# Decay attention of a four-layer kernel: GpSimd negates the row maxima, and the next scores wait for the maxima themselves

**Profiler page.** How to read it: one execution, slowest core, us unless ns; L and a number is a source line. 1 busy time by engine, 2 the same in 40 slices (tenths; PEclk the granted TensorE clock), 3 DMA queues, 4 the chain that set the end, 5 groups by cost and what they waited for, 6 DMA issues and landing times.

```text
span 7980.3 us, 106515 instructions
## 1 busy us (share of the span) xinstructions
PE 6837.9 (86%) x36960; PEld 4034.1 (51%) x36960; DVE 4910.7 (62%) x11072; ACT 4080.9 (51%) x9454; POOL 1501.7 (19%) x884
## 2 busy tenths in 40 slices
PE   7888888889887888888888888889888997888888
PEld 4545545545544545555454555545555554444455
DVE  5556556556556787777777777754555444444455
ACT  4445435435436676766667676543344333333444
POOL 0000000000003353633335363400000000000000
PEclk9999999999998988998998899889999998999899
DMA  1000000000001010100101010010000005456655
GB/s 61 4 4 6 4 3 7 3 3 6 4 6 61 24 37 27 31 29 26 29 26 38 27 33 29 26 52 9 6 6 6 9 6 145 113 130 139 140 139 121
DMA packets 214064, 314.22 MB, mean 39 GB/s; under 512 B 10112, under 2 KB 143360, under 8 KB 211712
## 3 DMA queue, kind: packets, MB, share of 16 engines
q1 hardware_dynamic: 213520, 307.19, 14.9%
HBM read 205.17 MB, written 102.50 MB: 39 GB/s over the span
## 4 chain that ended last, share of the span: by engine, by line
PE 71%; DVE 13%; ACT 8%; issue 4%; DMA 3%; DVEq 0%; SPq 0%; another core or an unknown queue 0%; ACTq 0%
PE psum L608 13%; PE psum L1390 11%; PE psum L1054 8%; PE psum L820 7%; PE psum L788 6%; PE psum L1376 5%; PE psum L809 5%; PE psum L1067 4%; PE psum L1892 3%; ACT arena L921 3%; PE psum L768 2%; DMA x_sb<-x_mid 2%; DVE arena L872 2%; ACT arena L908 2%; PE psum L1795 1%
## 5 line engine op out<-in xcount | busy, mean ns | idle before, releaser
L921 ACT ACTIVATE arena<-arena 128x512 f32<-128x512 f32 (+3 forms) x2304 | 1390.6, 609 | 100.6 <-DVE arena L872 72.5
L1474 POOL TENSOR_TENSOR arena<-arena 128x1024 f32<-128x1024 f32 x512 | 1221.1, 2388 | 1104.3 <-DVE arena L1530 1098.6
L1530 DVE TENSOR_TENSOR_SCAN arena<-arena,psum 128x512 f32<-128x512 f32 x960 | 1161.0, 1217 | 84.7 <-PE psum L1376 23.5
L820 PE MATMUL psum<-const,arena 128*128 128x128 f32 x6912 | 1023.1, 288 | 91.4 <-ACT arena L908 77.6
L1390 PE MATMUL psum<-arena,const 128*128 128x512 f32 x2048 | 1048.8, 605 | 0.0
L820 PEld LDWEIGHTS psum<-const,arena 128*128 128x128 f32 x6912 | 772.8, 145 | 438.3 <-ACT arena L921 253.0
L1376 PEld LDWEIGHTS psum<-const,arena 128*128 128x128 f32 x3840 | 506.5, 148 | 601.5 <-issue 545.6
L788 PE MATMUL psum<-arena 32*128 32x512 f32 (+6 forms) x4608 | 631.1, 553 | 173.5 <-DVE arena L872 106.7
L872 DVE CUSTOM_DVE_ANT_0 arena<-psum,edge 128x512 f32<-128x512 f32 (+3 forms) x1280 | 606.6, 527 | 224.2 <-PE psum L788 223.7
L608 PE MATMUL psum<-arena 128*128 128x512 f32 (+6 forms) x1552 | 652.2, 568 | 89.9 <-SPq L342 34.8
L1376 PE MATMUL psum<-const,arena 128*128 128x128 f32 x3840 | 605.5, 286 | 109.8 <-ACT arena L1447 109.8
(11 more groups left out here) (195 smaller groups left out, 8639.1 us busy)
## 6 DMA issues: line engine op xcount, KB each, us to landing
arena<-bc_mid SPq DMA_DIRECT2D x272, 256.0 KB, 3.3
rel_mid<-arena SPq DMA_DIRECT2D x32, 1026.0 KB, 15.1
arena<-rel_mid SPq DMA_DIRECT2D x32, 1024.0 KB, 5.7
rel_mid<-arena SPq DMA_DIRECT2D x32, 770.0 KB, 12.0
arena<-rel_mid SPq DMA_DIRECT2D x32, 768.0 KB, 4.6
rel_mid<-arena SPq DMA_DIRECT2D x32, 514.0 KB, 10.1
arena<-rel_mid SPq DMA_DIRECT2D x32, 512.0 KB, 5.1
x_sb<-x_mid SPq DMA_DIRECT2D x27, 512.0 KB, 3.9
```

The source lines that it names most:

```text
L820: last = nc.tensor.transpose(ring_bank(s)[:, kb * P:(kb + 1) * P], at.t[:, (n - 1) % 2, e, kb * P:(kb + 1) * P], ident)
L921: nc.scalar.activation(strip, strip, ACT.Exp, scale=1.0 if at.mode == "decay" else -1.0, bias=at.nmx[:, 4 * (n % 2) + e:4 * (n % 2) + e + ...
L1474: nc.gpsimd.tensor_tensor(sc.hc[:, k % 4], sc.hs[:, k % 3], sc.c_all[:, k // 2 % 4].rearrange("p (o s) -> p o s", o=1).to_broadcast([P, NH ...
L1530: nc.vector.tensor_tensor_scan(sc.hs[:, k % 3, e], sc.da[:, q % 6], addend, 0.0, ALU.mult, ALU.add).then_inc(scan_done, 1)
```

**Old kernel.**

- profiled execution, its own time: 7982.13 us
- its span in the trace: 7980.3 us
- PE busy: 6837.9 us (86%)
- PEld (weight loads) busy: 4034.1 us (51%)
- DVE busy: 4910.7 us (62%)
- ACT busy: 4080.9 us (51%)
- POOL busy: 1501.7 us (19%)
- the chain that ended last: PE 71%, DVE 13%, ACT 8%, issue 4%, DMA 3%

**Reference program.**

```python
def _L0_attn_ref(x, W_q, W_k, W_v, W_o, W_down_kv, W_up_k, W_up_v):
    H = 16; HD = D // H; LAMBDA_DECAY = 0.01
    q = x @ W_q
    k = x @ W_k
    v = x @ W_v
    latent_kv = (k + v) @ W_down_kv
    k_rec = (latent_kv @ W_up_k).reshape(b, s, H, HD).transpose(0, 2, 1, 3)
    v_rec = (latent_kv @ W_up_v).reshape(b, s, H, HD).transpose(0, 2, 1, 3)
    qh = q.reshape(b, s, H, HD).transpose(0, 2, 1, 3)
    scores = jnp.einsum('bhqd,bhkd->bhqk', qh, k_rec) / math.sqrt(d)
    t = jnp.arange(s, dtype=jnp.float32)
    decay = jnp.exp(-LAMBDA_DECAY * jnp.abs(t[:, None] - t[None, :]))
    scores = scores * decay[None, None, :, :]
    attn = jax.nn.softmax(scores, axis=-1)
    out = jnp.einsum('bhqk,bhkd->bhqd', attn, v_rec)
    out = out.transpose(0, 2, 1, 3).reshape(b, s, d)
    return out @ W_o
```

**Change tried.** VectorE's negation is gone, with its waits on VectorE's own earlier steps. The pass over the scores counts a new semaphore, `max_found`, by one for each head. TensorE's next scores and the start of the output projection wait for that one. GpSimd waits for each pair of maxima and writes the negated pair, and counts `max_ready`, for which exp still waits. GpSimd's broadcast copies are interleaved with these negations. Two waits keep buffers safe: GpSimd waits for the exps of quad n-2 before it overwrites their negated maxima, and VectorE waits for GpSimd's negations of quad n-2 before it overwrites those maxima.

```diff
@@ semaphores
+        max_found = sem("max_found")
@@ quads_tensor
                     if n:
-                        nc.tensor.wait_ge(max_ready, 4 * n)
+                        nc.tensor.wait_ge(max_found if at.mode == "decay" else max_ready, 4 * n)
...
                 if n == at.quads:
-                    nc.tensor.wait_ge(max_ready, 4 * at.quads)
+                    nc.tensor.wait_ge(max_found if at.mode == "decay" else max_ready, 4 * at.quads)
@@ quads_vector
+                    if at.mode == "decay" and n >= 2:
+                        nc.vector.wait_ge(max_ready, 4 * n - 4)
                     for e in range(4):
...
                         if at.mode == "decay":
-                            v.step(nc.vector.tensor_tensor_reduce(
+                            nc.vector.tensor_tensor_reduce(
                                 at.t[:, n % 2, e, 0:kw], bank(e)[:, 0:kw], factor, 1.0, -LOWEST, op, ALU.max,
-                                at.mx[:, c:c + 1]))
-                            if e >= 2:
-
-                                nc.vector.wait_ge(dve_step, v.count - (e == 2))
-                                two = slice(4 * (n % 2) + 2 * (e - 2), 4 * (n % 2) + 2 * (e - 1))
-                                nc.vector.tensor_scalar(at.nmx[:, two], at.mx[:, two], -1.0, None, ALU.mult
-                                                        ).then_inc(max_ready, 2)
+                                at.mx[:, c:c + 1]).then_inc(max_found, 1)
@@ new, called once in each decay attention in place of the loop over inverse_gpsimd
+        def decay_gpsimd(at):
+
+            for n in range(at.quads):
+                if n >= 2:
+                    nc.gpsimd.wait_ge(exp_ready, 4 * (n - 1))
+                for half in range(2):
+                    nc.gpsimd.wait_ge(max_found, 4 * n + 2 * half + 2)
+                    two = slice(4 * (n % 2) + 2 * half, 4 * (n % 2) + 2 * half + 2)
+                    nc.gpsimd.tensor_scalar(at.nmx[:, two], at.mx[:, two], -1.0, None, ALU.mult).then_inc(max_ready, 2)
+                if n >= NI and n % NI == 0:
+                    inverse_gpsimd(at, n // NI - 1)
+            inverse_gpsimd(at, at.groups - 1)
@@ block0
                 quads_gpsimd(A.at)
-                for g in range(A.at.groups):
-                    inverse_gpsimd(A.at, g)
+                decay_gpsimd(A.at)
```

**After the run.** The kernel needs nearly the same time, 0.21% less.

The kernel after takes 7965.05 us, the median of 14 runs (7962.29 to 7968.85), against 7982.29 us before in the same measurement, also over 14 runs. The ratio is 0.9979, with a 95% interval from 0.9971 to 0.9987: 17.2 us less, 0.21%. A second measurement of the same two kernels gave 7968.45 us over 11 runs against 7981.16 us over 15, a ratio of 0.9984 (0.9975 to 0.9993), 12.7 us less. Each interval holds the other measurement.

What follows compares the result with a forecast made beforehand. TensorE was taken to bound most steps within a decay attention; early steps (0.75 us) and late copies (0.6 us) gave about 1.35 us per attention, about 11 us for eight, hence 7971 us, range 7961 to 7980 us.

Steps and rivals of the forecast that it cites:

- Both terms of the sum: Per decay attention: three early steps after TensorE's first waits, 0.75 us, and late VectorE copies every fourth quad, 0.6 us.
- the bound of 0.2%: Whole kernel: chance 0.15 of faster by over 0.2%, 0.80 within 0.2%, 0.05 slower by over 0.2%.
- TensorE bounds the settled steps, and taking the negation away buys almost nothing in those.: Settled steps: the chain stays on TensorE, 4.07 us without a gap, so 0.17 us off VectorE gains almost nothing.
- Every fourth step VectorE's copies are late; 0.2 us, three times.: Every fourth quad, late VectorE copies hold up the value products; 0.2 us gained each, three times per attention, 0.6 us.
- Three early steps gain 0.25 us each.: Attention start: scores wait for VectorE's last negation; removing the wait's tail gains 0.25 us in three steps, 0.75 us.
- GpSimd's negation should not delay exp.: The first maxima are found one VectorE pass before their old negation, leaving room for slower GpSimd; the second are needed later.
- The strongest way to the other side: Slow GpSimd makes exp 0.25 us later in each of 128 quads; ScalarE delays the transposes; about 8014 us.

**Why the prediction was right, and where its sum was off.**

I forecast 7971 us, 11 us less than before, in a range from 7961 to 7980 us. The two measurements gave 7965 and 7968 us. The direction and the range held, and so did the main of the mechanism: the gain came at the start of an attention and in every fourth step. Both terms of the sum were too small, and the clock, which the sum left out, took back 1.8 us of what was missing. That the total came out as near as it did is in part luck. The first measurement, 0.21%, lies just past the bound of 0.2% that I gave a chance of 0.15, the second, 0.16%, within it.

**The main cause.** The trace of the kernel after is 13.2 us shorter than the one before, and the stage, the eight decay attentions, each taken from VectorE's first pass to the first output product, is 13.55 us shorter by itself (559.0 us in all against 572.6). An attention has 16 steps, one for four heads and 128 queries. The change did two things there, and neither gives much alone. It took the negation out of VectorE's queue, and it let the next scores start as soon as the last pass is done. With the release alone the kernel took 7979.91 us against 7980.94, and the stage 569.9 us against 572.6; with the negation on GpSimd alone 7985.19 us, and the stage 571.3 us. With both, the stage took 559.0 us. The thirteen steps that follow the first two, which the clock does not disturb, say it most cleanly: 444.1 us before, 443.4 with the release alone, 442.7 with the negation on GpSimd alone, 433.6 with both. In the settled part two limits lay just above TensorE's own 4.07 us per step. One was VectorE's load: it was busy for 33.6 us between 90 and 125 us of the trace, and in every fourth step the negation behind the last pass, with a reciprocal on top, delayed its copies and with them the value products, so that the step took 4.36 us. With the release alone that step was still 4.36 us. The other was the loop of passes, negation and scores, which took 4.14 us by itself, as the first steps show when the clock is held up. With the negation on GpSimd alone the long step was gone, but the loop took about 4.16 us in every step, as the scores started 0.42 us after the last pass had ended. With both changes the loop takes 3.80 us and the copies are in time, so TensorE is the limit, at 4.07 us in each of these steps.

**"TensorE bounds the settled steps, and taking the negation away buys almost nothing in those."** It held for the steps that it meant. Counted from transposes to transposes, a full step took 4.07 us before and after, and a step with the extra transposition of the reciprocals 4.81 us before and 4.80 after. The starts of VectorE's passes do move (4.14 to 4.07 us, and 4.74 to 4.81), but that is only where VectorE stands within TensorE's step.

**"Every fourth step VectorE's copies are late; 0.2 us, three times."** The place was right, and 0.2 us was right for the copies, but the step loses more. The transposes were 4.36 us apart before and are 4.07 us apart after: 0.29 us, three times, 0.88 us per attention where I had 0.6. TensorE in such a step before, and the one that answers to it after:

```profile
110.36 2.06 PE L820 MATMUL psum<-const,arena 128*128 128x128 f32 x16
112.43 1.14 PE L788 MATMUL psum<-arena 32*128 32x512 f32 x8
```

```profile
110.17 2.06 PE L821 MATMUL psum<-const,arena 128*128 128x128 f32 x16
112.16 1.14 PE L789 MATMUL psum<-arena 32*128 32x512 f32 x8
```

The value products follow at 113.72 us before and at 113.23 after. From the scores to the value products it is 1.29 us before and 1.07 after, 0.22 us for the copies. The trace prints only 0.15 us of idle time for it, because groups that follow each other without a stall overlap by 0.07 us in this view. From the transposes to the scores it is 2.07 us before and 1.99 after: the scores, too, were released some 0.08 us late, by the loop of 4.14 us. I had put that wait at nothing; as the scores still touch the transposes, no idle time is printed for it. Mending it alone moves it: with the release alone the scores were in time, and the value products stood idle for 0.23 us where they had for 0.15, in a step of 4.36 us as before.

**"Three early steps gain 0.25 us each."** This term was too small as well. Of the 16 waits that I counted with 29.8 us in all, eight are the wait of 3.1 us behind the first scores, which make up 24.9 us, and the other eight are 0.4 to 0.8 us long; the count of three steps was right. With 20 transposes, whose result nobody reads, put into TensorE's first wait in both kernels, so that the clock stays up, the first two steps take 8.28 us together before and 7.60 after, and the third 4.14 and 3.80: 0.34 us for each, 1.03 us per attention where I had 0.75. The end of the wait gives 0.27 of it: the scores started 0.33 us after the end of the last pass's readout (59.48 to 59.81 us in the trace) and start 0.06 us after it now (60.08 to 60.14). I had estimated 0.25. The other 0.07 us I had left out: the negation of the first pair stood between the third and the fourth pass and moved their starts from 0.61 to 0.68 us apart. With the release alone, and the clock high, the first two steps take 7.85 us. So the sum for one attention should have been 1.9 us, not 1.35, and the eight about 15.2 us; the two kernels with the filled wait differ by 15.3 us in the stage.

**The clock, which the prediction left out.** TensorE waits about 3 us for VectorE at the start of each attention. In the kernel before the granted clock falls after that wait from 1.00 to 0.50, which is the lower of the two levels, 1.2 GHz, and the first two steps take 8.73 us in seven attentions and 9.67 in the first, in place of 8.28. With the 20 transposes put into the wait the clock does not fall in any of the sixteen attentions of the two filled kernels, so the fall comes from the wait. After the change the same wait is 2.8 us and the fall comes in five of the eight attentions, with 8.39 to 9.75 us, and not in the other three, with 7.60. In the sum the change gains 3.7 us in these steps where 5.5 would be gained at a steady clock. That is 1.8 us given back, and it brings 15.3 us down to the 13.5 of the traces.

**"GpSimd's negation should not delay exp."** It held. The first quad before, by the timeline, from the readout of the second head's maximum to exp:

```profile
58.11 0.08 DVE L862 DVE_READ_ACCUMULATOR2_ANT arena<- 128x1 f32 x1
...
58.72 0.16 DVE L869 TENSOR_SCALAR arena<-arena 128x2 f32<-128x2 f32 x1
...
58.91 0.72 ACT L921 ACTIVATE arena<-arena 128x512 f32<-128x512 f32 x1 [2.60 <-DVE arena L869]
```

and after:

```profile
58.78 0.08 DVE L865 DVE_READ_ACCUMULATOR2_ANT arena<- 128x1 f32 x1
...
59.05 0.22 POOL L948 TENSOR_SCALAR arena<-arena 128x2 f32<-128x2 f32 x1 [28.39 <-DVE arena L865]
59.30 0.72 ACT L918 ACTIVATE arena<-arena 128x512 f32<-128x512 f32 x1 [2.30 <-POOL arena L948]
```

exp came 0.80 us after the readout began, and comes 0.52 us after it now. On VectorE the negation of the first pair stood behind a pass that it did not need. GpSimd takes 0.21 us for it, against 0.17 on VectorE, and starts 0.19 us after the readout has ended (58.86 to 59.05). The Trainium skill, in "Perfetto Trace Analysis", section "GPSIMD Engine Instruction", advises against trusting a GpSimd span by itself and prefers the distance between the starts of consecutive instructions. The nearest to that in this trace is the distance to the exp that waits for it. The trace agrees: 0.25 us lie between the start of the negation and the start of exp, and the span is 0.22 of them.

**The strongest way to the other side** was that GpSimd wakes so late that exp, and so every one of 128 steps, comes 0.25 us later, for 8014 us. It did not come: ScalarE's waits for the negation fell from 28.1 to 22.2 us. What comes near it is the kernel in which the scores wait for GpSimd too, and there a settled step took 4.16 us, 0.09 more than TensorE needs.

**What stays open.** The first measurement gave 17.2 us, the second 12.7, and both traces of the kernel after differ from the trace before by 10.5 to 13.2 us. The stage accounts for 13.5 in both. The intervals of the two measurements, some 10 to 23 and 6 to 20 us, hold each other's value and the 13.5 us, so nothing needs a second cause; they do not exclude one either. The code after the last attention, which is the same in all of these kernels, took from 5782.8 to 5792.0 us in their traces, and this spread of some us was not followed further. In the steps with the extra transposition TensorE still stands idle for 0.09 us after it (105.02 to 105.10 us in the trace after), which no run looked into.

**What to carry to other kernels.**

When a small instruction sits between a producer and the release of its next input, ask separately what it costs the engine's queue and what it costs the release. If both limits lie just above the third, removing one gives next to nothing (0.7 or 1.5 us here), and removing both gives the whole (10.5 us). Size a term by the distance between the starts of the same group in the chain, in a step that has the stall and one that hasn't, and not by the idle time that is printed beside the waiter: that time left out the overlap of groups that run without a stall, and a second small wait in the same step. After a wait of some us on TensorE, look at the granted clock in short stretches before and after. A fall avoided in one place can be paid for by another later in the same program, so compare the time at the lower clock over the whole trace as well.

**What the runs showed of the hardware.**

The falls of the granted clock repeat. Two profiles of the same kernel had the fall in the same five of eight attentions, with first steps equal to within 0.1 us, while attentions with the same code in one program differ by up to 2.15 us (7.60 to 9.75). I take it that the fall depends on when the wait comes in the program. That was not tried by itself.

Keeping TensorE busy with 20 needless transposes through its first wait in each attention held the clock at 1.00 there, but did not pay in the kernel after: the stage was 6.3 us shorter, the intervals between the stages were 9.2 us longer, and the span 0.5 us longer. The time at the lower clock moved and hardly shrank: 24 us less in the stages, 41 us more between them, and 1129.8 us in all against 1133.2.

The negation on GpSimd has nearly the same length in all 256 executions, 212 to 218 ns, while VectorE runs its passes, its copies from PSUM and the reciprocal beside it. By the Trainium skill, "SBUF — State Buffer", section "Who interferes with whom", a VectorE instruction with at most one input in SBUF, outside the modes that use two ports, does not contend with GpSimd; the passes here read one operand from PSUM and one from SBUF, and the trace agrees: a pass took 0.69 us in the mean before and after the change.
